# Two layers of attention and experts: heads scaled by GpSimd, biases folded into matrices, cubic roots, a new order

## The edit

- Attention's result is scaled by the inverse sums of the heads on GpSimd, a stage of its own, once for each half of a chunk, in place of DVE. `att_done` now counts halves, and a semaphore `att_summed` tells GpSimd that DVE's sums are there.
- The biases of layer 0's projections, of the convolution and of layer 1's projections are no longer added by matmuls of their own. The transposed activations get 1 added in their eviction by ACT (`ACT.Copy` with a bias of 1.0), and the matrices are changed once, at the start, so that the added ones bring the bias: PE makes the sums, DVE changes the matrices (`means`, `shape`). The shared gate and up matrices are changed too, as they read the same activations. The gains of two of the layer norms move into the matrices as well.
- The inverse square roots on DVE take one step of Newton and one cubic step, seven instructions after the first guess, in place of three Newton steps of three instructions each; on GpSimd they stay as they were.
- The costs of several stages in the scheduler, all tables of starting priorities and the search itself are new: 33 further walks with priorities shaken by seeded numbers follow, and the last one's order is used.

```diff
+ROOT_PART = 0.375 ** 0.2
...
+MEAN = 1.0 / D
...
-NORM_AT = dict(zip(NORMS, (-156, -382, -510, 247, 393, -292, 275, 187, 241)))
-ROUTE_AT = (-320, -522, 109, 622, -1513)
-BLOCKS_AT = ((-901, -456), (537, 144), (62, 1378), (264, 378), (-299, -164))
-CHAIN_AT = {0: (-53, -166), 1: (-84, 340), 2: (-63, -385), 3: (412, 1559), 4: (-363, 750),
-            5: (-1060, -1464), 6: (1344, 1312), 7: (497, 210)}
-ATT_AT = (241, -36, 1615, 742, 1311, 712, 478, 1140, 262, 338, 666, 1155, 1091, -445, 1725, 951)
-MIX_AT = {0: (-355, -190, -501, -445), 1: (626, 890, 950, 1807)}
-POOL_AT = ((95, -138, -245, -140, -59), (-195, 21, 183, -385), (99, 418, 227, 564))
+NORM_AT = dict(zip(NORMS, (-584, -249, -1323, -608, 622, 497, -66, 356, 1200)))
+ROUTE_AT = (-2258, -600, 268, -50, -981)
+BLOCKS_AT = ((-658, -899, 384, 1153), (-237, 178, 1, 60), (-13, 895, 1227, 997), (-1062, -170, 1033, 1519), (-659, -399, -407, 419))
+CHAIN_AT = {0: (80, -176, -895, -572), 1: (377, 157, 637, 1009), 2: (1297, 682, -666, -1793),
+            3: (237, 650, 1033, 1012), 4: (-715, -152, -268, 801), 5: (-1651, -1385, -2263, -2452),
+            6: (2078, 1238, 1445, 1276), 7: (999, 517, 296, 3)}
+ATT_AT = (-240, 499, 394, 436, 619, 340, 690, 1179, 964, 1483, 1016, 993, 631, -963, 1389, 1309)
+OUT_AT = (-254, 224, 814, 525, 876, 822, 870, 1136, 1302, 995, 1257, 1586, 1142, -101, 1758, 1138)
+MIX_AT = {0: (-1043, -399, -39, -712), 1: (-1083, 1296, 645, 2218)}
...
+SHAKES = (2322050, 3937526, 5553002, 10763704, 12157448, 14556905, 18072941, 23529132, 24812010, 27076844, 28819024,
...
+    def shaken(self, begun, latest, length, number):
+        def draw():
+            nonlocal number
+            number = (number * 1103515245 + 12345) % 2 ** 31
+            return number / 2 ** 31
+        for _ in range(3):
+            draw()
+        part = 1.0 if draw() < 0.5 else draw()
+        middle = draw() * length
+        width = 40 + draw() * draw() * 600
+        u = draw()
+        size = 1 + 30 * u * u
+        by_queue = {queue: draw() - 0.5 for queue in self.queues}
+        mix = draw()
+        of = {(queue[0], name): by_queue[queue] for queue, names in self.queues.items() for name in names}
+        places = {}
+        for key in self.stages:
+            v = draw() - 0.5
+            place = part * begun[key] + (1 - part) * latest[key]
+            if abs(begun[key] - middle) < width * 0.5:
+                place += size * (of[key] + mix * v)
+            places[key] = place
+        return places
 
     def orders(self):
         needs, users = self.links()
         backwards = {queue: names[::-1] for queue, names in self.queues.items()}
-        places, shortest = {key: x[1] for key, x in self.stages.items()}, None
+        def forth(places):
+            return self.walk({key: round(x * 1e4) for key, x in places.items()}, self.queues, needs, True)
+        def latest(ended):
+            back, _ = self.walk({key: round(-x * 1e4) for key, x in ended.items()}, backwards, users, False)
+            length = max(back.values())
+            return {key: length - x for key, x in back.items()}
+        places, best = {key: x[1] for key, x in self.stages.items()}, None
         for n in range(self.WALKS):
-            ended, found = self.walk({key: round(x * 1e4) for key, x in places.items()}, self.queues, needs, True)
-            if shortest is None or max(ended.values()) < shortest:
-                shortest, best = max(ended.values()), found
+            ended, found = forth(places)
+            if best is None or max(ended.values()) < max(best[0].values()):
+                best = ended, found
             if n < self.WALKS - 1:
-                back, _ = self.walk({key: round(-x * 1e4) for key, x in ended.items()}, backwards, users, False)
-                places = {key: max(back.values()) - x for key, x in back.items()}
-        return best
+                places = latest(ended)
+        ended, found = best
+        for number in SHAKES:
+            begun = {key: x - self.stages[key][0] for key, x in ended.items()}
+            ended, found = forth(self.shaken(begun, latest(ended), max(ended.values()), number))
+        return found
...
-            p.stage("PE", "att", ("attT", behind), 0.5, at + 0.5, ("DVE", ("out", behind, 3)), ("DVE", ("hid", c, 1)))
+            p.stage("PE", "att", ("attT", behind), 0.5, at + 0.5, ("POOL", ("scale", behind, 1)), ("DVE", ("hid", c, 1)))
...
+            p.stage("POOL", "scale", ("scale", c, h), 1.1, -97, ("DVE", ("out", c, 2 * h + 1)))
...
+        mean0, mean_conv, mean1 = [piece(early, 1700 + D * i, [D]) for i in range(3)]
+        less_row = piece(early, 1700 + 3 * D, [D])
+        less_cols = piece(early, 1700 + 4 * D, [2])
...
+            def scale(c, h):
+                pool.wait_ge(att_summed, c * 2 + h + 1)
+                out_t = att[:, 2 * h:2 * h + 2, :].rearrange("p t (h d) -> p t h d", d=DH)
+                nc.gpsimd.tensor_tensor(out_t, out_t, head_rec[h].unsqueeze(3).to_broadcast([P, 2, H, DH]),
+                                        ALU.mult).then_inc(att_done, 1)
...
+            def shape():
+                pe.wait_ge(prep_act, 1)
+                pe.wait_ge(row_ready, 1)
+                pe.wait_ge(means_ready, 1)
+                pe.wait_ge(w_shared, 32)
+                qkv1 = sm[:, S_WQ1:S_WQ1 + QKV]
+                nc.tensor.matmul(M0[:, 0:QKV], mean0, wqkv[:, :], start=True, stop=False)
+                nc.tensor.matmul(M0[:, 0:QKV], less_row[0:1, :], bias_row[0:1, R_QKV0:R_QKV0 + QKV],
+                                 start=False, stop=True)
+                nc.tensor.matmul(M1[:, :], mean0, shared_gu[:, :], start=True, stop=True)
+                nc.tensor.matmul(M2[:, 0:QKV], mean1, qkv1, start=True, stop=False)
+                nc.tensor.matmul(M2[:, 0:QKV], mean0[0:1, :], bias_row[0:1, R_QKV1:R_QKV1 + QKV],
+                                 start=False, stop=True)
+                conv, last = sm[:, S_CONV:S_CONV + TAPS * D], (TAPS - 1) * D
+                nc.tensor.matmul(AY[:, 0:last], mean_conv, conv[:, 0:last], start=True, stop=True)
+                nc.tensor.matmul(AY[:, last:], mean_conv, conv[:, last:], start=True, stop=False)
+                nc.tensor.matmul(AY[:, last:], mean0[0:1, :], bias_row[0:1, R_CONV:R_CONV + D], start=False, stop=True)\
+                    .then_inc(shape_done, 1)
...
-                pe.wait_ge(att_done, c + 1)
+                pe.wait_ge(att_done, 2 * (c + 1))
...
-                nc.tensor.matmul(bank[:, 0:QKV], xT[:, t * P:(t + 1) * P], wqkv[:, :], start=True, stop=False)
-                nc.tensor.matmul(bank[:, 0:QKV], ones_h[0:PART_ROWS, :], bias(R_QKV0, QKV),
-                                 start=False, stop=True).then_inc(qkv_done, 1)
+                nc.tensor.matmul(bank[:, 0:QKV], xT[:, t * P:(t + 1) * P], wqkv[:, :], start=True, stop=True)\
+                    .then_inc(qkv_done, 1)
...
-                    nc.tensor.matmul(bank[:, :], ones_h[0:PART_ROWS, :],
-                                     bias(R_CONV, D).unsqueeze(1).to_broadcast([PART_ROWS, TILES, D]),
-                                     start=True, stop=False)
                     for t in range(TILES):
                         s, at = t // (SEQ // P), (t % (SEQ // P)) * P
                         for tap in range(TAPS):
                             last = nc.tensor.matmul(bank[:, t * D:(t + 1) * D], m.convT[u][:, s, at + tap:at + tap + P],
                                                     sm[:, S_CONV + tap * D:S_CONV + (tap + 1) * D],
-                                                    start=False, stop=(t == TILES - 1 and tap == TAPS - 1))
+                                                    start=(tap == 0), stop=(tap == TAPS - 1))
...
-                                     sm[:, S_WQ1:S_WQ1 + QKV], start=True, stop=False)
-                    nc.tensor.matmul(bank[:, 0:QKV], ones_h[0:PART_ROWS, :], bias(R_QKV1, QKV),
-                                     start=False, stop=True).then_inc(q1_done[lane][u], 1)
+                                     sm[:, S_WQ1:S_WQ1 + QKV], start=True, stop=True)\
+                        .then_inc(q1_done[lane][u], 1)
...
-                nc.scalar.copy(xT, A1[:, :]).then_inc(xT_copied, 1)
+                nc.scalar.activation(xT, A1[:, :], ACT.Copy, bias=1.0).then_inc(xT_copied, 1)
...
-                                                    ACT.Identity, scale=col(C_GCONV), bias=col(C_BCONV))
+                                                    ACT.Copy, bias=1.0)
...
                 elif k in (5, 15):
-                    g, b = (C_GATTN, C_BATTN) if k == 5 else (C_GBOOM, C_BBOOM)
                     act.wait_ge(zT_filled[lane][u], turn * 3 + (2 if k == 5 else 3))
-                    nc.scalar.activation(m.hT[u], bank[:, :], ACT.Identity, scale=col(g), bias=col(b))\
-                        .then_inc(zT_copied[lane][u], 1)
+                    if k == 5:
```

(101 more changed lines are left out.)

100 lines of the change are left out of this document (65 added, 35 removed).

## The computation

```python
# layer 0; xn = layernorm(x)
q = xn @ Wq + bq;  kv = (xn @ Wdown + bdown) @ Wup + bup     # 16 heads of 8
att = einsum('bthd,btgd->bthg', q, k) / sqrt(8)              # between the heads of one token
out = einsum('bthg,btgd->bthd', softmax(att), v) @ Wout + bout
w = top2(softmax(xn @ gate_w))                               # 8 experts
y = sum_e w[e] * ((silu(xn @ w_gate[e]) * (xn @ w_up[e])) @ w_down[e])
shared = (silu(xn @ ws_gate) * (xn @ ws_up)) @ ws_down
x = x + out + y + shared
# layer 1; xn = layernorm(x), then a branch with its own residual stream
z = xn + conv(_ln(xn, g, b)) + conv_b                        # 4 taps, causal
h = _ln(z, g, b);  q, k, v = h @ W.T + b
z = z + cumsum(cumsum(q) / n * k) / n * v
z = z + gelu(_ln(z, g, b) @ Wb.T + bb) @ Wu.T + bu
# experts: 14, two per token, gelu, clip(xn + moe, -100, 100)
x = x + z + clip(xn + moe, -100, 100)
```

## The kernel as it stood

| what | value |
|---|---|
| time, median of 3 | 1217.07 us (1215.84 to 1218.33) |
| profiled execution, its own time | 1215.93 us |
| its span | 1214.1 us |
| PE busy | 1021.8 us (84%), 5699 matmuls |
| DVE busy | 1073.0 us (88%), 1992 instructions |
| ACT busy | 648.7 us (53%) |
| GpSimd (POOL) busy | 676.1 us (56%), 704 instructions |
| chain that ended last | DVE 50%, PE 24%, issue 12%, POOL 10%, ACT 3% |

### Profiler output for the unedited kernel

The page is one execution under the profiler, slowest core; times in us unless marked ns, Lnnn a source line. Parts: engine busy times, 40 slices in busy tenths (PEclk is TensorE's granted clock), DMA queues, the critical chain, the costliest instruction groups (busy, mean ns, idle before and its releaser), DMA issues.

```text
span 1214.1 us, 18813 instructions
## 1 busy us (share of the span) xinstructions
PE 1021.8 (84%) x5699; PEld 781.1 (64%) x5699; DVE 1073.0 (88%) x1992; ACT 648.7 (53%) x1510; POOL 676.1 (56%) x704
## 2 busy tenths in 40 slices
PE   4766158999989899988918698899989899999996
PEld 3545136888768777666706365776777678866862
DVE  5698999999999899999999999989998999745725
ACT  3344125455354655466504547676667676666753
POOL 4188888881078761043878778300287725777425
PEclk9966779999999999999957898999899899999998
DMA  9970126775567343121112114874664778656862
GB/s 333 309 185 33 42 89 206 205 210 173 161 175 229 113 135 110 44 87 42 40 45 84 41 46 126 268 222 121 181 211 123 221 229 233 193 152 179 256 199 74
DMA packets 179779, 185.79 MB, mean 153 GB/s; under 512 B 23231, under 2 KB 136895, under 8 KB 179551
## 3 DMA queue, kind: packets, MB, share of 16 engines
q1 hardware_dynamic: 118191, 127.62, 35.5%
q0 software_dynamic: 16384, 33.59, 9.4%
q10 hardware_dynamic: 45104, 23.37, 6.6%
HBM read 128.98 MB, written 59.19 MB: 155 GB/s over the span
## 4 chain that ended last, share of the span: by engine, by line
DVE 50%; PE 24%; issue 12%; POOL 10%; ACT 3%; DMA 1%; POOLq 0%; DVEq 0%; ACTq 0%
DVE att_work L1628 8%; DVE att_work L1602 6%; DVE att_work L1619 6%; DVE att_work L1598 6%; POOL rows L975 6%; PE M L1098 5%; PE M L1066 4%; DVE act_b L1573 3%; POOL xs L962 2%; DVE x_all L1645 2%; PE C L1028 2%; DVE ch_stats L1684 1%; DVE stats L1450 1%; PE C L987 1%; DVE att_work L1615 1%
## 5 line engine op out<-in xcount | busy, mean ns | idle before, releaser
L975 POOL DMA_INDIRECT rows<-ys,pos_u x256 | 284.7, 1112 | 213.3 <-DMA ys<-yb 106.1
L962 POOL DMA_INDIRECT xs<-xn_all,pos_u x256 | 320.3, 1251 | 104.3 <-issue 76.7
L1098 PE MATMUL M<-w_ring,act_b 128*128 128x128 f32 x1304 | 186.4, 287 | 0.9 <-ACT xbT L1284 0.9
L1066 PE MATMUL M<-xbT,w_ring 128*128 128x128 f32 (+1 forms) x992 | 177.7, 317 | 11.1 <-ACT xbT L1284 9.4
L1098 PEld LDWEIGHTS M<-w_ring,act_b 128*128 128x128 f32 x1304 | 165.6, 195 | 26.8 <-issue 15.6
L1066 PEld LDWEIGHTS M<-xbT,w_ring 128*128 128x128 f32 x992 | 143.2, 197 | 34.9 <-ACT xbT L1284 15.3
L1598 DVE TENSOR_TENSOR att_work<-att_work 128x2048 f32<-128x2048 f32 x64 | 144.8, 2286 | 0.0
L1619 DVE TENSOR_TENSOR att_work<-att_work 128x2048 f32<-128x2048 f32 x64 | 144.8, 2285 | 0.0
L1602 DVE TENSOR_REDUCE att_work<-att_work 128x256 f32<-128x2048 f32 x64 | 144.6, 2278 | 0.0
L1628 DVE TENSOR_REDUCE att_work<-att_work 128x128 f32<-128x2048 f32 x64 | 142.7, 2251 | 0.1
L1294 ACT ACTIVATE act_b<-M,w_ring 128x128 f32<-128x128 f32 x340 | 97.0, 368 | 51.3 <-PE M L1066 50.6
(11 more groups left out here) (282 smaller groups left out, 2003.0 us busy)
## 6 DMA issues: line engine op xcount, KB each, us to landing
w_ring<-packed SPq DMA_DIRECT2D x170, 289.0 KB
xb<-xs SPq DMA_DIRECT2D x163, 128.0 KB
ys<-yb ACTq DMA_DIRECT2D x163, 128.0 KB
w_ring<-wgu SPq DMA_DIRECT2D x78, 256.0 KB
xs<-rows SPq DMA_DIRECT2D x17, 640.0 KB, 8.6
w_ring<-wd SPq DMA_DIRECT2D x78, 128.0 KB
x_all<-x SPq DMA_DIRECT2D x8, 512.0 KB, 11.8
xs<-xn_all,pos_u POOLq DMA_INDIRECT x256, 2.3
```

Source lines behind the costliest of these rows:

```text
L962: pool.indirect_dma_start(xs[ROUTES[r][2]], bass.IndirectOffsetOnAxis(ap=pos_u[:, s, t:t + 1], axis=0), xn_all[:, t, :], None).then_inc(sc ...
L975: pool.indirect_dma_start(rows[:, n % ROWS_RING, t, s, :], None, ys[r], bass.IndirectOffsetOnAxis(ap=pos_u[:, s, at:at + 1], axis=0))\
L1066: last = nc.tensor.matmul(M1[:, f * BT + s * n:f * BT + (s + 1) * n], weights(slot, layer, s)[:, f * P:(f + 1) * P], xbT[:, b % 2, s * n:( ...
L1098: last = nc.tensor.matmul(bank[:, t * D:(t + 1) * D], act_b[:, b % 2, f, t * P:(t + 1) * P], down[:, f * D:(f + 1) * D], start=(layer == 0 ...
```

## Timing with the edit

The kernel needs nearly the same time, 0.41% less.

The changed kernel takes 1211.99 us (median of 12 runs, 1206.32 to 1216.42) beside 1215.97 us of the kernel before (12 runs): a ratio of 0.9959, 95% interval 0.9942 to 0.9977. It is faster, by 4 us where about 25 were forecast, and outside the stated range.

A forecast was written before the change was run, and what follows sets the result against it. The prediction took DVE to bound the kernel over most of its span and PE behind 1050 us. From 1217 us it took 19 for DVE and 5 for PE, giving 1193, then 2 for the order: 1191 us, range 1176 to 1207.

The forecast's parts named there:

- DVE's work: Scalings, idle time ahead of them and root steps leave DVE, matrix shaping comes: net about 19 us less.
- Waits for scalings in GpSimd's queue: DVE waits for scalings queued behind gathers, or the tail stretches: loses 30 us, ending at 1223 us; slower had chance 0.09.
- The scaling on GpSimd: Attention's 32 multiplications by the inverse sums leave DVE: 13.6 us, and about 1.1 us idle ahead of them.
- That nearly all of it is on the path: DVE's net saving of about 19 us was taken to shorten the kernel by nearly all of it.
- GpSimd's price: Each of 32 multiplications of 128x256 on GpSimd takes about 0.6 us, at worst some 2 us, hidden unless queued.
- The matrices: Dropped bias matmuls gain 5 us of PE's time at the end; shaping costs DVE about 3.4 us once, early.
- The matmuls removed: Bias matmuls of attention, the second layer's chains and the convolution leave PE: near 50 us in all.
- The cubic roots: On DVE, seven instructions of nine in each of 20 roots: 40 fewer, about 7 us.
- The order: The new order of stages may return a little of DVE's idle time, put at 2 us.

## Looking back

### Why the prediction's sum was wrong

The prediction added up what leaves DVE and PE: 19 us of DVE's work and 5 us of PE's at the end, and 2 us for the order. (Its own terms for DVE, 13.6, 1.1 and 7 less 3.4, make 18.3 us.) It took nearly all of DVE's share to be on the path. Waits for scalings in GpSimd's queue it named only as a way in which it might fail, with a chance of 0.09 for a slower kernel.

**Main cause.** The scaling on GpSimd, meant to be the largest gain, was a loss. With all scalings back on DVE, and the other edits and the new order kept, the kernel takes 1207.38 us (ratio to the kernel before 0.9914), the changed one 1211.99 us (0.9959). With only the first three chunks' scalings back on DVE, six instructions of 0.43 us, it takes 1202.12 us (0.9879), 0.8% less than the changed kernel. So the loss sits where these six stand in GpSimd's queue behind scatters: up to 54 us after DVE's sums are done. PE transposes the scaled result, and all that stands behind these transposes in PE's order comes later with them. Between 96 and 300 us of the span DVE then waits 3.25 us until PE has read the first chunk's result, so that the next one may be written, and 6.21 us for a matmul behind the third chunk's transposes, which themselves waited 5.83 us for the scaling. It is busy for 192.13 of 204 us there, beside 202.14 with the old instructions in the new order and 201.00 with the six back in place. The granted clock was 0.83 there, and 0.84 with the six back, so it does not explain the difference.

**DVE's work: about right.** Busy time fell by 17.8 us where a net 19 were forecast. **That nearly all of it is on the path: wrong for the scaling.** This is the step that failed. It went by the profile's shares: a DVE that is 88% busy makes each microsecond of its work look like time of the kernel. But the instruction that was taken away stood between DVE's sums and PE's next work, and its new place added a handoff to that chain, which the sum put at nothing. With all scalings on DVE, and all else as in the changed kernel, DVE is busy 1065.6 us and idle 140.4; moving them saves 10.4 us of busy time and adds 11.9 us of idle time. With the moved scaling as the only edit, and the order of the kernel before, the scaled result comes a median of 2.8 us after the sum in place of 0.46 us, PE waits 61.9 us for it in place of 35.7, and the kernel takes 1237.49 us, 1.6% more than before.

**A long wait of PE is not the loss by itself.** The kernel before has one of 32.9 us on end for DVE's scaling, the changed one has one of 30.0 us for GpSimd's. What counts is whether DVE comes to need what PE holds back. Before, DVE was busy for 198.28 of the 204 us between 96 and 300 us, in the changed kernel for 192.13.

**GpSimd's price: about right, and not the cause.** 0.6 us was forecast for one scaling, at worst some 2 us. The median was 0.64 us, the longest 2.63 us, the mean 1.16 us. The Trainium skill, in "SBUF — State Buffer" under "Who interferes with whom", says that a DVE instruction with two SBUF inputs contends with a GpSimd instruction that reads SBUF, and calls the ports that they share an exclusive lock. The trace agrees: all ten scalings that took over 1.8 us began while DVE was in one of its 2.28 us products, and none that began beside one of its sums took over 0.65 us. DVE's longest product grew from 2352 to 2719 ns. In sum its 128 products took 1.7 us more (289.6 to 291.3 us).

**The matrices: the sign right, the size more than forecast.** The prediction had 5 us gained by PE behind attention against 3.4 us of DVE's work at the start, 1.6 us net. With the biases back in matmuls the new order takes 1217.33 us, so the matrices gain 0.39%, 4.7 us; by the two intervals this is uncertain by about 3 us. At the start the prediction counted DVE's part alone (3.3 us in the trace) and left out that PE's matmuls for the sums stand ahead of the first projection, 9 us in the changed kernel. With the matrices as the only edit, and the order of the kernel before, that shows: the stretch behind attention is 5 us shorter, 210.4 in place of 215.6, but attention's first weighted sum starts 11.2 us later, and the kernel takes 0.7% more (1225.2 us). In the new order the first projection comes at 49.5 us even without the edits, beside 42.0 in the kernel before, and the edits delay it to 52.2 only; the first weighted sum starts at 98.2 us with the edits and 95.9 without.

**The matmuls removed were worth half of what their rows add up to.** These rows of PE before, two projections with their bias matmuls (start, length), show why:

```profile
117.48 0.81 PE L1127 MATMUL A<-wqkv,att_work 128*128 128x384 f32 x2
118.13 0.33 PE L1128 MATMUL A<-bias_parts,ones_h 65*128 65x384 bf16 x1
118.30 0.81 PE L1127 MATMUL A<-wqkv,att_work 128*128 128x384 f32 x2
118.95 0.33 PE L1128 MATMUL A<-bias_parts,ones_h 65*128 65x384 bf16 x1
```

A bias matmul begins 0.16 us before its neighbour's end, and the next projection begins 0.17 us after that: about 0.17 of its 0.33 us are time of PE. From projection to projection this is 0.82 us; in the changed kernel, without the bias, the next matmul starts 0.64 us after a projection. Over the 144 that went, this is an estimate of some 24 us, not 50. PE's busy time fell by 5.1 us only: the matmuls that shape the matrices took 9 us of it back, and what took the rest stays open.

**The cubic roots: as forecast, if the edits add up.** From the ratios of the new order without edits (1.0016) and with matrices and roots but not the scaling (0.9914), both together are worth 1.02%, 12.4 us; less the 4.7 us of the matrices, some 7.7 us are left for the roots, where 7 were forecast. The roots were not run alone, and the uncertainty of such a remainder is over 4 us, so their share is not shown.

**The order: worth nothing by itself, and some 26 us to the edits.** The old instructions in the new order take 1218.06 us (1.0016, interval 0.9998 to 1.0035), where the prediction hoped for 2 us. With all edits the order of the kernel before takes 1238.3 us and the new one 1212. With the old instructions, the new order lets PE come to its transposes a median of 12.6 us after DVE's sum, where the order before comes after 2.5 us, and so it hides the handoff in most chunks. For the first three chunks it leaves PE 12.8, 3.8 and 12.7 us, and the result came from GpSimd after 39.9, 5.5 and 18.2 us. Why its search left just these scalings behind scatters stays open.

The steps from kernel to kernel, as ratios: new order +0.16%, then roots and matrices -1.02%, then the scaling +0.45%, together -0.41%. Each step is the difference of two measured kernels, so they add up by construction. Forecast for the scaling alone was -14.7 us; it came out at +5.5 us, and these 20 us are as large as nearly the whole miss of 21 us (1191 forecast, 1212 measured); beside it the order gave 4 us less than forecast and the matrices 3 us more.

### What to carry to other kernels

Before an instruction moves from the busiest engine to an idler one, look at who waits for its result and at what will stand ahead of it in the new engine's queue; the length of the instruction there says nothing of when it comes. Where the order is fixed when the kernel is built, an edit and the order are one change: the matrices gain 0.4% in one order and cost 0.7% in the other. So try an edit in an order that was found with it, and try each edit undone in that same order. A move need not be all or nothing: with the first three chunks left on DVE, the move of the other thirteen gains some 5 us (1202.12 us, beside 1207.38 with all sixteen on DVE).

### What the runs showed of the hardware that was not expected

- A GpSimd multiplication of 128x256 takes 625 to 641 ns undisturbed, 1.5 times DVE's 425 ns for the same one, and up to 2649 ns beside DVE's products.
- A bf16 bias matmul behind an fp32 one of the same bank costs PE about 0.17 us of the 0.33 us that its row shows.
